# ScalarE subtracts the mean in two normalizations, and one bias moves to the last node pass

### What is the reference?

```python
h = maximum(layernorm(x), 0);  x = x + L0_gnn(h, edges)              # PNA, both directions
h = maximum(layernorm(x), 0);  x = x + L1_gnn(h, edges)              # GCN
h = maximum(layernorm(x), 0);  x = x + L2_gnn(h, edges, edge_attr)   # messages, softmax, sums per node
h = maximum(layernorm(x), 0);  x = x + L3_gnn(h, edges)              # two GAT layers

def layernorm(x):
    m, v = mean(x, -1), var(x, -1)
    return (x - m) / sqrt(v + 1e-5)

def L2_gnn(x, edges, edge_attr):
    messages = concat(x[n1], x[n2], edge_attr) @ fe_w.T + fe_b
    sums = segment_sum(softmax(leaky_relu(messages, 0.01)), n1)
    return concat(x, sums) @ fh_w.T + fh_b
```

### Which lines change?

In the input's normalization and the second node pass, VectorE now makes only the negated mean, and ScalarE subtracts it in 16 instructions of 128x64 (a bias for each node) before it squares. The second node pass has two sets of normalization tiles and three x2 tiles, is unrolled over all 50 chunks (before it was a loop over pairs), and its engines take their steps in another order: VectorE begins chunk s, sums the squares of s-1, takes the products of s-2, and then makes h of s-1. It no longer adds fh_b (node_b) to the base that it stores. The last node pass adds node_b itself: VectorE in a pass of its own ahead of the normalization, and GpSimd through a combined bias last_b in an addition that was there before.

```diff
@@ -984,8 +984,8 @@
         self.sum, self.off, self.sq = sb("sum", [P, CJ]), sb("off", [P, CJ, D]), sb("sq", [P, CJ, D])
         self.var, self.dev = sb("var", [P, 2, CJ]), sb("dev", [P, 2, CJ])
         self.inv = sb("inv", [P, 2, CJ])
-        self.centered, self.squared, self.var_made, self.dev_made = (
-            sem(x) for x in ("centered", "squared", "var_made", "dev_made"))
+        self.centered, self.squared, self.var_made, self.dev_made, self.meaned = (
+            sem(x) for x in ("centered", "squared", "var_made", "dev_made", "meaned"))
 
     def vector(self, dve, link, c, x, out, degree=None):
 
@@ -997,6 +997,17 @@
         link(dve.tensor_reduce(self.sum[:, :], x, AX.X, ALU.add))
         link(dve.tensor_scalar(self.sum[:, :], self.sum[:, :], 1.0 / D, None, ALU.mult))
         dve.tensor_tensor(self.off[:, :, :], x, wide(self.sum[:, :], D), ALU.subtract).then_inc(self.centered, 1)
+
+    def mean(self, dve, link, c, x):
+        link(dve.tensor_reduce(self.sum[:, :], x, AX.X, ALU.add))
+        dve.tensor_scalar(self.sum[:, :], self.sum[:, :], -1.0 / D, None, ALU.mult).then_inc(self.meaned, 1)
+
+    def center_and_square(self, act, c, x):
+        ready(act, self.meaned, c)
+        for j in range(CJ):
+            ins = act.activation(self.off[:, j, :], x[:, j, :], ACT.Identity, bias=self.sum[:, j:j + 1])
+        ins.then_inc(self.centered, 1)
+        self.square(act, c)
 
     def variance(self, dve, link, c, degree=None):
         if degree is not None:
@@ -1102,7 +1113,8 @@
             def _(act):
                 for ch in range(S.CH + 1):
                     if ch < S.CH:
-                        norm[ch % 2].square(act, ch // 2)
+                        ready(act, loaded[ch % 2], ch // 2, 16)
+                        norm[ch % 2].center_and_square(act, ch // 2, xin[ch % 2])
                     if ch:
                         e, u = ch - 1, (ch - 1) % 2
                         norm[u].root(act, e // 2)
@@ -1120,7 +1132,7 @@
                     ready(dve, loaded[u], m, 16)
                     if m:
                         dve.wait_ge(made, ch - 1)
-                    norm[u].center(dve, link, m, xin[u][:, :, :])
+                    norm[u].mean(dve, link, m, xin[u][:, :, :])
 
                 def second(ch):
                     u, m = ch % 2, ch // 2
@@ -2132,21 +2144,22 @@
 def gcn_out_pass(nc, S, K, base, delta, W, base_out, ends_out):
 
 
+
     n = "e"
-    pairs = S.CH // 2
+    CH, NX = S.CH, 3
     with Stage(nc) as c:
-        def two(x, shape):
-            return [c.enter_context(nc.sbuf_tensor(f"{n}_{x}{u}", shape, F32)) for u in range(2)]
+        def many(x, shape, count):
+            return [c.enter_context(nc.sbuf_tensor(f"{n}_{x}{u}", shape, F32)) for u in range(count)]
 
         def sem(x):
             return c.counter(f"{n}_{x}")
 
-        xin, din, x2, xb, h = (two(x, [P, CJ, D]) for x in ("xin", "din", "x2", "xb", "h"))
-        z, row = two("z", [P, CJ, D]), two("row", [P, CJ, ER])
+        xin, din, h, z = (many(x, [P, CJ, D], 2) for x in ("xin", "din", "h", "z"))
+        x2, row = many("x2", [P, CJ, D], NX), many("row", [P, CJ, ER], 2)
 
         p_z = c.enter_context(nc.psum_tensor(f"{n}_p_z", [P, CJ // 4, 2, 256], F32))
         turn = Turner(nc, c, f"{n}_t")
-        norm = Norm(nc, c, f"{n}_norm")
+        norm = [Norm(nc, c, f"{n}_norm{u}") for u in range(2)]
         loaded, stored = ([sem(f"{x}{u}") for u in range(2)] for x in ("loaded", "stored"))
         own, x2_made, h_made, z_ready, z_made, row_made = (sem(x) for x in (
             "own", "x2_made", "h_made", "z_ready", "z_made", "row_made"))
@@ -2161,77 +2174,84 @@
         with nc.Block() as block:
             @block.sync
             def _(sp):
-                def first(c, u, m):
-                    if not (isinstance(c, int) and c < 2):
-                        sp.wait_ge(x2_made, c - 1)
+                for e in range(CH):
+                    u = e % 2
+                    if e >= 2:
+                        sp.wait_ge(x2_made, e - 1)
                     for src, dst in ((base, xin), (delta, din)):
-                        sp.dma_start(dst[u][:, :, :], chunk(S, src, c)).then_inc(loaded[u], 16)
-                skewed(sp, pairs, first, nothing)
+                        sp.dma_start(dst[u][:, :, :], chunk(S, src, e)).then_inc(loaded[u], 16)
 
             @block.tensor
             def _(pe):
-                def second(c, u, m):
-                    ready(pe, h_made, c)
-                    turn.tensor(pe, K, c, lambda j: h[u][:, 2 * j:2 * j + 2, :].rearrange("p a f -> p (a f)"))
-                    ready(pe, turn.copied, c, 2)
-                    before(pe, z_made, c)
+                for e in range(CH):
+                    pe.wait_ge(h_made, e + 1)
+                    turn.tensor(pe, K, e, lambda j: h[e % 2][:, 2 * j:2 * j + 2, :].rearrange("p a f -> p (a f)"))
+                    pe.wait_ge(turn.copied, 2 * (e + 1))
+                    if e:
+                        pe.wait_ge(z_made, e)
                     turn.products(pe, lambda j: p_z[:, j // 2, j % 2, 0:2 * EW], W.node_w[:, :], z_ready)
-                skewed(pe, pairs, nothing, second)
 
             @block.scalar
             def _(act):
-                def first(c, u, m):
-                    if not (isinstance(c, int) and c == 0):
-                        turn.scalar(act, c - 1, z_ready)
-                    norm.scalar(act, c)
-
-                def store(c, u):
-                    ready(act, z_made, c)
+                def store(e):
+                    u = e % 2
+                    act.wait_ge(z_made, e + 1)
                     act.copy(row[u][:, :, 2 * MSG:ER], z[u][:, :, :]).then_inc(row_made, 1)
-                    ready(act, row_made, c)
-                    for src, dst in ((z, base_out), (row, ends_out)):
-                        act.dma_start(chunk(S, dst, c), src[u][:, :, :]).then_inc(stored[u], 16)
-
-                def second(c, u, m):
-                    if not (isinstance(c, int) and c == 0):
-                        store(c - 1, 1 - u)
-                skewed(act, pairs, first, second)
-                turn.scalar(act, S.CH - 1, z_ready)
-                store(S.CH - 1, 1)
+                    act.dma_start(chunk(S, base_out, e), z[u][:, :, :]).then_inc(stored[u], 16)
+                    act.wait_ge(row_made, e + 1)
+                    act.dma_start(chunk(S, ends_out, e), row[u][:, :, :]).then_inc(stored[u], 16)
+
+                for s in range(CH + 2):
+                    if 1 <= s <= CH:
+                        norm[(s - 1) % 2].root(act, (s - 1) // 2)
+                    if s < CH:
+                        act.wait_ge(x2_made, s + 1)
+                        norm[s % 2].center_and_square(act, s // 2, x2[s % NX])
+                    if 1 <= s <= CH:
+                        turn.scalar(act, s - 1, z_ready)
+                    if s >= 2:
+                        store(s - 2)
                 for u in range(2):
-                    act.wait_ge(stored[u], 32 * pairs)
+                    act.wait_ge(stored[u], 32 * (CH // 2))
 
             @block.vector
             def _(dve):
-                chain = Chain(dve, own)
-
-                def first(c, u, m):
-                    ready(dve, loaded[u], m, 32)
-                    dve.tensor_tensor(x2[u][:, :, :], xin[u][:, :, :], din[u][:, :, :], ALU.add).then_inc(x2_made, 1)
-                    ready(dve, x2_made, c)
-                    norm.center(dve, chain.link, c, x2[u][:, :, :])
-                    chain.link(dve.tensor_tensor(xb[u][:, :, :], x2[u][:, :, :], by_node(W.node_b[:, :], D), ALU.add))
-
-                def normed(c, u, m):
-                    norm.variance(dve, chain.link, c)
-                    norm.normed(dve, chain.link, c, h[u][:, :, :]).then_inc(h_made, 1)
-                    ready(dve, h_made, c)
-
-                def second(c, u, m):
-                    ready(dve, z_ready, c)
-                    before(dve, stored[u], m, 32)
+                link = Chain(dve, own).link
+
+                def first(e):
+                    u = e % 2
+                    dve.wait_ge(loaded[u], 32 * (e // 2 + 1))
+                    dve.tensor_tensor(x2[e % NX][:, :, :], xin[u][:, :, :], din[u][:, :, :], ALU.add).then_inc(x2_made, 1)
+                    dve.wait_ge(x2_made, e + 1)
+                    norm[u].mean(dve, link, e // 2, x2[e % NX][:, :, :])
+                    dve.wait_ge(norm[u].meaned, e // 2 + 1)
+
+                def take(e):
+                    u = e % 2
+                    dve.wait_ge(z_ready, e + 1)
+                    if e >= 2:
+                        dve.wait_ge(stored[u], 32 * (e // 2))
                     for q in range(2):
-                        dve.tensor_tensor(of_pairs(z[u], q), product(q, 0, D), of_pairs(xb[u], q), ALU.add)
-                        ins = dve.tensor_tensor(of_pairs(row[u], q)[:, :, 0:2 * MSG], product(q, D, EW), W.msg_b[:, :].unsqueeze(1)
```

(35 more changed lines are left out.)

### What did one profiled run look like?

One profiled execution on the slowest core, in us unless ns is written; L12 is line 12 of the kernel. 1 busy time (PEld: TensorE's weight loads), 2 busy tenths in 40 slices (PEclk: granted clock), 3 DMA queues, 4 the chain that ended last, 5 costly groups with the idle time before them and its releaser, 6 DMA issues. The chain is left out here.

```text
span 10931.1 us, 123161 instructions
## 1 busy us (share of the span) xinstructions
PE 6678.0 (61%) x34010; PEld 5289.4 (48%) x34010; DVE 6955.7 (64%) x16828; ACT 3330.2 (30%) x6808; POOL 6157.2 (56%) x5978
## 2 busy tenths in 40 slices
PE   3556666666365763332653333358888988886776
PEld 2445555555355552222552222246666666665665
DVE  6978888888598872222982222246676877776665
ACT  0122222222497430000330000037774433331111
POOL 0057777777366007776007777731114777776777
PEclk8777777777688995555665555567778999995555
DMA  5334343222444871111551111123332222232222
GB/s 205 110 125 129 124 127 88 78 79 74 136 123 125 302 248 29 33 33 45 216 203 40 40 40 40 40 78 133 134 135 82 69 71 70 71 74 67 73 74 67
DMA packets 725443, 1100.63 MB, mean 101 GB/s; under 512 B 285262, under 2 KB 417424, under 8 KB 717410
## 3 DMA queue, kind: packets, MB, share of 16 engines
q1 hardware_dynamic: 472064, 599.71, 18.2%
q0 software_dynamic: 194960, 237.16, 8.5%
q10 hardware_dynamic: 57796, 256.44, 5.7%
HBM read 652.73 MB, written 468.34 MB: 103 GB/s over the span
## 5 line engine op out<-in xcount | busy, mean ns | idle before, releaser
L1971 POOL DMA_INDIRECT m_got<-ends,m_who x784 | 745.4, 951 | 802.4 <-DVE m_who L2071 563.8
L1597 PE MATMUL s2d_p_row<-s2d_at,s2d_hot_turned 128*128 128x208 f16 x3136 | 554.8, 366 | 783.2 <-DVE s2d_found L1763 775.7
L1496 POOL DMA_INDIRECT s2d_ends<-h,index_a x784 | 815.9, 1041 | 239.1 <-issue 237.0
L1597 PEld LDWEIGHTS s2d_p_row<-s2d_at,s2d_hot_turned 128*128 128x128 f16 x3136 | 419.7, 139 | 892.6 <-issue 457.1
L1405 POOL DMA_INDIRECT gcn_got<-scaled,index_a x392 | 376.0, 959 | 679.6 <-POOLq L66 560.5
L2008 PE MATMUL m_p_m<-weights_edge_w,m_at 32*128 32x16 f32 x784 | 181.8, 368 | 840.7 <-DVE m_m L2084 839.4
L2392 POOL TENSOR_TENSOR v_hx<-v_x,weights_bias 128x1024 f32<-128x1024 f32 x50 | 119.4, 2390 | 933.9 <-DMA out_nodes<-v_ob 919.5
L806 POOL DMA_INDIRECT agg_b<-d2s_rows,index_b x392 | 422.1, 1077 | 325.5 <-DVE d2s_rows L941 229.0
L2008 PEld LDWEIGHTS m_p_m<-weights_edge_w,m_at 32*128 32x128 f32 x784 | 174.1, 323 | 885.1 <-issue 882.8
L2079 DVE TENSOR_TENSOR m_m<-m_p_m,m_got 128x64 f32<-128x64 f32 x98 | 22.0, 225 | 911.7 <-DMA m_got<-ends,m_who 911.7
L1412 POOL DMA_INDIRECT gcn_delta<-gcn_rows,index_a x392 | 471.6, 1203 | 126.2 <-issue 119.8
(11 more groups left out here) (503 smaller groups left out, 22071.4 us busy)
## 6 DMA issues: line engine op xcount, KB each, us to landing
hx<-v_hx ACTq DMA_DIRECT2D x50, 1152.0 KB
s2d_fl<-flags_a SPq DMA_DIRECT2D x98, 512.0 KB
d2s_fl<-flags_b SPq DMA_DIRECT2D x98, 512.0 KB
ends<-e_row ACTq DMA_DIRECT2D x50, 768.0 KB
tx<-v_tx ACTq DMA_DIRECT2D x50, 528.0 KB
agg_a<-zeros POOLq DMA_DIRECT2D x25, 1040.0 KB, 41.8
agg_b<-fill_b SPq DMA_DIRECT2D x25, 1040.0 KB, 6.7
o_ga<-agg_a SPq DMA_DIRECT2D x50, 520.0 KB
```

What stands on the lines that cost most here:

```text
L1496: pool.indirect_dma_start(ends[g % NG][:, k, j, :], None, table, slots_of(index, j, g, k)).then_inc(gathered[g % NG][k], 16)
L1597: ins = pe.matmul(p_row[:, i, 0:S.HI], hot_turned[u][:, j, k * P:(k + 1) * P], at[u][:, w, j, :], start=(w == 0 and j == 0), stop=(w == 1 ...
L1971: pool.indirect_dma_start(got[r][:, k, j, :], None, ends, bass.IndirectOffsetOnAxis(who[r][:, k, j:j + 1], 0)).then_inc(gathered[r], 16)
```

### How fast was the old version?

| | before |
|---|---|
| median of 3 runs | 10926.6 us |
| the profiled execution's own time / its span | 10932.65 / 10931.1 us |
| busy PE / VectorE / ScalarE / GpSimd | 6678.0 / 6955.7 / 3330.2 / 6157.2 us |
| input's normalization, 130 to 625 us: busy PE / VectorE / ScalarE | 255.20 / 460.02 / 63.62 us |
| second node pass, 5170 to 5720 us: busy PE / VectorE / ScalarE | 333.13 / 490.28 / 168.11 us |
| last node pass, 7230 to 8320 us: busy PE / VectorE / ScalarE | 934.89 / 733.37 / 763.90 us |
| granted clock of TensorE in these three | 0.72 / 0.66 / 0.76 |

### What happened to the run time?

Change in run time: -0.36%.

The changed kernel takes 10889.3 us (median) against 10928.9 us for the kernel before on the same chip: ratio 0.9964, 95% interval 0.9954 to 0.9974, which is -28 to -50 us. The profiled executions have spans of 10876.8 and 10931.1 us; that of the changed kernel is the shortest of its nine.

The account below looks back on a forecast made before the run. VectorE's work was taken to bound the input's normalization, a ring across engines the second node pass, and ScalarE, for which VectorE waits, the last; -58 + 24 + 5 = -29 us gave 10898 us, range 10855 to 10945.

Parts of the forecast that it names:

- its subtraction is saved whole: Input's normalization: VectorE hardly pauses, so nearly the whole subtraction is saved, about 1.16 us x 50, or -58 us.
- ScalarE's sixteen pieces: Input's normalization: 128x64 pieces at about 0.22 us each, some 3.5 us a chunk, fit under VectorE's counting.
- the ring: Second node pass: take, h, transposes, copies and products wait in turn, 11.1 us a chunk against 10.60, about +24 us.
- a stage that the ring does not hold: Second node pass: if not held by that ring, it gains and the kernel's time falls to about 10850 us.
- an added pass of 1.22 us a chunk: Last node pass: VectorE's added pass mostly sinks into its 4.6 us a chunk of waiting for ScalarE, +5 us.
- The forecast of -29 us: Whole kernel: sum of the three stages, -58 + 24 + 5 us, giving 10898 us.

### Why was the prediction right?

The change gains 57 us in the input's normalization and loses 26 us in the second node pass. That is the main cause of the measured -39.6 us (-28 to -50 us by the interval); the traced stages sum to about -33 us with the last node pass at -2.

- **Input's normalization: VectorE hardly pauses, so its subtraction is saved whole, -58 us.** Right. The step of a chunk went from 9.50 to 8.34 us, -57 us in all. With this part of the change alone the kernel took 10850.3 us, 0.9945 of the kernel before (0.9931 to 0.9958).
- **ScalarE's sixteen pieces cost about 0.22 us each and fit under VectorE's counting.** A little low, and without effect: 196.4 us busy for 800 pieces is 0.245 us each, 3.9 us a chunk instead of 3.5. VectorE did not wait for the squares in this stage. The Trainium skill, "ScalarE: Activation LUTs", section "What ACT_TABLE_LOAD costs", gives 280 ns + 0.833 ns per element for such an instruction with a per-partition bias, and an overlap of about 93 ns between instructions back to back; worked out from these figures, as an estimate, one of 64 elements takes 333 ns, or 240 ns in a row. The trace agrees with both: a mean length of 334 ns, and 245 ns each in a row.
- **Second node pass: VectorE loses two passes, but the new order makes a ring of take (VectorE adds the products out of PSUM), h, transposes, copies and products of 11.1 us, +24 us.** Right, and the decisive step. The stage went from 10.61 to 11.13 us a chunk, +26 us, and VectorE stood 178 us waiting for the products. The terms came out as priced: products of 4.95 us on average (put at 4.93), h with its reciprocal 1.57 us (1.5), a take of 1.99 us. The prediction put the take at 2.06 us; the rows it read begin with the transposes, 0.08 us ahead of the take. With only the order of take and h exchanged, a chunk took 8.53 us, the stage 418 us instead of 545 us, and the kernel 10748.8 us, 0.9849 of the kernel before. There the granted clock rose from 0.65 to 0.79; but with products of the same 4.67 us a chunk took 9.11 us instead of 10.90. With 0.28 us more, for the changed kernel's mean product of 4.95 us, a chunk would take 9.4 us; by this estimate the order alone gives about 85 of the 127 us, or more, by which the stage became shorter. The division at a fixed clock was not measured. The swap took far more than the prediction allowed for a stage that the ring does not hold (about 10850 us).
- **Last node pass: an added pass of 1.22 us a chunk sinks into waits for ScalarE, +5 us.** The sum was right, the size of the pass was not: it takes 2.13 us on average. The idle time before VectorE's scaling of the GAT products (its units in the prediction) fell from 231.8 to 151.2 us and took 80.6 of the 106.6 us. So the waits were long enough for a pass of nearly twice the price, which the prediction had not foreseen. With the bias put back into the second node pass, the kernel's ratio was 0.9968 (0.9955 to 0.9981) against 0.9964 (0.9954 to 0.9974), so no difference between the two places shows.
- **What is left.** The forecast of -29 us is 10 us short of the measured median difference, which the interval of -28 to -50 us covers. Between the last h of the input's normalization and the first scaling in the first node pass after the edges, kernels with the same code there took from 2924 to 2939 us (2939 in the trace of the kernel before, 2925 in that of the changed one), so a remainder of 10 us is not ascribed to a cause.

Beyond the prediction, taking the bias addition out of the second node pass in its old order changed nothing (ratio 0.9995, 0.9985 to 1.0004): the pass had run while ScalarE squared, and VectorE then waited 56.1 us for the squares.

### What carries over to other kernels?

When steps of a pipeline are reordered, add up the ring that the new order closes, across engines, and not only the shorter list of the engine that was busy: here 2.45 us a chunk came off VectorE, and the stage became slower, because h of the next chunk stood behind the take of the last one. Put what feeds another engine ahead of what only drains it: that one swap was worth 125 us, a part of which came with a higher clock. A pass on a busy engine may be filling a wait, so look at what it would wait for without that pass before counting it as a gain.

### What did the hardware show that was not expected?

The added pass of the last node pass was priced at 1.22 us, like its neighbours of the same shape, and took 2.13 us on average. The timeline of the changed kernel, and then that of the kernel before at the same place:

```profile
7641.09 2.36 POOL L2414 TENSOR_TENSOR v_hx<-v_x,weights_last_b 128x1024 f32<-128x1024 f32 x1 [18.53 <-DMA out_nodes<-v_ob]
...
7641.77 2.76 DVE L2540 TENSOR_TENSOR v_xs<-v_x,weights_node_b 128x1024 f32<-128x1024 f32 x1
...
7644.57 1.22 DVE L997 TENSOR_REDUCE v_norm_sum<-v_xs 128x16 f32<-128x1024 f32 x1
```

```profile
7725.75 2.35 POOL L2392 TENSOR_TENSOR v_hx<-v_x,weights_bias 128x1024 f32<-128x1024 f32 x1 [18.16 <-DMA out_nodes<-v_ob]
7727.37 1.21 DVE L997 TENSOR_REDUCE v_norm_sum<-v_x 128x16 f32<-128x1024 f32 x1
```

The addition began while GpSimd's addition ran and ended at 7644.53 us, 1.08 us after GpSimd's end at 7643.45: as if it had been held until then. GpSimd kept its 2.36 us. The same holds for the rest of the 50: the 34 additions that began while GpSimd's addition ran all ended 1.07 to 1.10 us after its end, and the other 16 took 1.21 to 1.23 us. Where VectorE's addition began first, at 7246.44 us, it took 1.21 us, and GpSimd's, begun 0.02 us later, took 3.41 us. A sum over one tile beside the same GpSimd instruction, in the kernel before, kept its 1.21 us. The Trainium skill, "SBUF — State Buffer", section "SBUF: two separate sides", says that a VectorE instruction with two SBUF inputs and a GpSimd instruction that reads SBUF exclude each other, and that the later one waits; this trace agrees.

TensorE's granted clock in the second node pass, a mean over its two levels of 1.2 and 2.4 GHz, was 0.66 before, 0.65 in the changed kernel and 0.79 with the swap of take and h. There TensorE was busy for 233 us of 418 us instead of 335 us of 545 us, with the same transposes and products. Closer work and a higher clock came together; which brought the other was not tested.
